# The last four blocks' normalising factors spread by GpSimd and TensorE and not through DRAM, in an eight-slot software pipeline

**Profile.** One profiled execution on the slowest core, in us unless ns is written; L12 is line 12 of the kernel. 1 busy time (PEld: TensorE's weight loads), 2 busy tenths in 40 slices (PEclk: granted clock), 3 DMA queues, 4 the chain that ended last, 5 costly groups with the idle time before them and its releaser, 6 DMA issues.

```text
span 809.8 us, 14745 instructions
## 1 busy us (share of the span) xinstructions
PE 743.5 (92%) x3403; PEld 455.0 (56%) x3403; DVE 653.4 (81%) x1123; ACT 471.5 (58%) x811; POOL 148.9 (18%) x94
## 2 busy tenths in 40 slices
PE   7799999899999999999999999999999849999960
PEld 7798888788888733444444443444444316556530
DVE  5866999999952678888888888888888748888888
ACT  5326566345444576666666666565666426888860
POOL 0000000000000012322323232323223300009900
PEclk9989999999999999999999999999999958999995
DMA  9886665556666525544344444444444316007988
GB/s 382 270 323 160 162 163 155 133 143 164 165 160 163 146 79 152 148 127 149 133 143 130 144 131 145 135 143 136 141 141 133 105 47 278 1 0 269 418 337 350
DMA packets 66218, 137.77 MB, mean 170 GB/s; under 512 B 15632, under 2 KB 15760, under 8 KB 64912
## 3 DMA queue, kind: packets, MB, share of 16 engines
q1 hardware_dynamic: 66192, 137.48, 52.8%
HBM read 103.62 MB, written 33.82 MB: 170 GB/s over the span
## 4 chain that ended last, share of the span: by engine, by line
PE 67%; DVE 15%; issue 7%; SPq 4%; DMA 3%; ACT 2%; POOL 1%; DVEq 0%; ACTq 0%; POOLq 0%
PE bank_h L1106 16%; PE bank_h L1147 13%; PE bank_o L1162 13%; PE bank_h L1201 10%; PE bank_w L1155 7%; DVE arena L707 4%; DVE conv_acc L707 3%; PE bank_y L1137 3%; PE bank_t L1129 3%; SPq L355 2%; DVE bank_h L992 1%; PE bank_w L1075 1%; DVE arena L324 1%; DVE field L769 1%; DMA arena<-in_taps 1%
## 5 line engine op out<-in xcount | busy, mean ns | idle before, releaser
L1106 PE MATMUL bank_h<-field,arena 128*128 (+1 forms) x1024 | 224.2, 380 | 4.3 <-ACT arena L566 3.7
L1106 PEld LDWEIGHTS bank_h<-field,arena 128*128 128x128 f32 x1024 | 193.1, 189 | 34.5 <-issue 5.9
L511 POOL TENSOR_TENSOR arena<-t_var,half 128x8 f32<-128x8 f32 x64 | 105.2, 1643 | 546.4 <-DVE t_var L910 546.4
L620 ACT ACTIVATE arena<-bank_h,b_all 128x1024 f32<-128x1024 f32 x128 | 136.4, 1132 | 0.0
L1147 PE MATMUL bank_h<-y_t,w_c 64*128 64x512 f32 x512 | 127.3, 616 | 0.8 <-ACT arena L620 0.8
L563 ACT ACTIVATE field<-bank_h,dwb 128x256 f32 (+1 forms) x128 | 61.1, 477 | 111.9 <-PE bank_h L1106 111.9
L1162 PE MATMUL bank_o<-arena,w_s 128*64 128x512 f32 x512 | 124.0, 605 | 0.0
L634 ACT ACTIVATE arena<-bank_t 128x512 f32<-128x512 f32 x64 | 38.2, 597 | 132.5 <-DVE t_sum L926 132.5
L992 DVE SCALAR_TENSOR_TENSOR bank_h<-field,bn,bank_h 128x256 f32<-128x256 f32 (+1 forms) x228 | 94.5, 464 | 16.7 <-PE bank_h L1201 15.0
L1155 PE MATMUL bank_w<-arena,w_diag 128*128 128x512 f32 x128 | 76.5, 681 | 11.8 <-DVE arena L938 6.8
L959 DVE SCALAR_TENSOR_TENSOR arena<-bank_o,cols,arena 128x512 f32<-128x512 f32 x64 | 48.1, 751 | 39.8 <-PE bank_o L1162 39.8
(11 more groups left out here) (121 smaller groups left out, 840.5 us busy)
## 6 DMA issues: line engine op xcount, KB each, us to landing
arena<-in_taps SPq DMA_DIRECT2D x256, 137.0 KB, 2.9
arena<-in_x_blocks SPq DMA_DIRECT2D x64, 256.0 KB, 2.8
t_dram<-arena SPq DMA_DIRECT2D x64, 256.0 KB, 2.9
arena<-r_dram SPq DMA_DIRECT2D x128, 128.0 KB, 2.9
field<-in_xa SPq DMA_DIRECT2D x6, 2080.0 KB, 16.2
arena<-t_dram SPq DMA_DIRECT2D x24, 512.0 KB, 6.2
out<-arena SPq DMA_DIRECT2D x24, 512.0 KB, 4.1
field<-in_xa SPq DMA_DIRECT2D x4, 1040.0 KB, 8.0
```

What stands on the lines that cost most here:

```text
L511: pool.tensor_tensor(r, t_var[:, (k - 5) % 4, :].rearrange("p (t g) -> p t g", g=2), half[:].rearrange("p (t g) -> p t g", g=2), ALU.pow). ...
L620: nc.scalar.activation(hidden[:, kk % 2, q, :], bank_h[q][:], ACT.Gelu_apprx_tanh, bias=b1_all[:, q:q + 1]).then_inc(gelu_done, 1)
L1106: last = pe.matmul(conv_out[j], tap_ring[:, j, s * TAP_STEP:s * TAP_STEP + P], shifted(s)[:, 2 * m:2 * m + 2, c, 0:ROWS2], start=(s == 0), ...
```

**Old kernel.**

| what | value |
|---|---|
| time, median of 3 runs | 811.07 us |
| the profiled execution | 811.61 us, its span 809.8 us |
| busy: PE, DVE, ACT, POOL | 92%, 81%, 58%, 18% of the span |
| mean granted TensorE clock of the core | 0.962 of full speed |
| wait for the read back of the factors on the chain that ended last | 4.07 us from 645.50, 3.15 us from 655.25 |
| copy of `bank_w` out by ScalarE (L646), mean | 715 ns |

**Reference program.**

```python
x = x + conv_ref(_ln_c(x), ...)          # layer norm over channels, 7x7 depthwise conv, layer norm, MLP 64-256-64
t = _to_tokens(x)                         # (4, 256*64, 64)
t = t + ffn_ref(_ln_t(t), W, V, gamma, beta)
x = _from_tokens(t, x)

def _ln_t(v, eps=1e-05):
    m = jnp.mean(v, axis=-1, keepdims=True)
    s = jnp.var(v, axis=-1, keepdims=True)
    return (v - m) / jnp.sqrt(s + eps)

# in ffn_ref, seen as (32, 1024, 64):
Wx = jnp.einsum('bti,hi->bth', x, W)
flat = Wx.reshape(B * T, H)
mean, var = jnp.mean(flat, axis=0), jnp.var(flat, axis=0)
Wx = ((flat - mean) * jax.lax.rsqrt(var + BN_EPS) * gamma + beta).reshape(B, T, H)
def step(yt, wx_t):
    yt = jax.nn.sigmoid(wx_t + yt @ Vt)
    return (yt, yt)
```

**Modification.** For blocks 60 to 63 (`DIRECT` on), GpSimd multiplies the factors, broadcast over 64 columns, by ones into a tile of 128 x 512, TensorE transposes this tile in four pieces into `bank_y`, and VectorE multiplies the block by `bank_y`. The turn by VectorE and both DMAs through DRAM are left out for these blocks. The pipeline has two slots less: slot 67 does the product of blocks 59, 60 and 61, slot 68 that of 62, slot 69 that of 63. In slots 66 to 69 ScalarE copies `bank_w` out in the same slot and not in the next.

```diff
-        LAST = BLOCKS + 8
+        LAST = BLOCKS + 6
+        DIRECT = BLOCKS - 4
+        AT_END = {66: [58], 67: [59, 60, 61], 68: [62], 69: [63]}
...
 # SyncE
                 n = u - 6
-                if has(n):
+                if has(n) and not direct(n):
                     sp.wait_ge(r_turned, n + 1)
...
                 n = u - 7
-                if has(n):
+                if has(n) and not direct(n):
                     kk = (k - 7) % 4
-                    if not has(n + 1):
+                    if direct(n + 1):
                         sp.wait_ge(t_normed, n - 1)
...
 # GpSimd, behind the power
+                    if direct(n):
+                        pool.wait_ge(r_ready, n + 1)
+                        if direct(n - 2):
+                            pool.wait_ge(r_spread, n - 2 - DIRECT + 1)
+                        to = y_scaled[:, n % 2, :].rearrange("p (t g c) -> p t g c", t=BT, g=2)
+                        pool.tensor_tensor(to, r.unsqueeze(3).to_broadcast([P, BT, 2, C]),
+                                           ones[:].rearrange("p (t g) -> p t g", g=2).unsqueeze(3).to_broadcast([P, BT, 2, C]),
+                                           ALU.mult).then_inc(r_widened, 1)
...
 # ScalarE
-                keep_done()
+                for n in [] if at_end(u - 1) else wx_blocks(u - 1):
+                    keep_done(n)
...
+                for n in wx_blocks(u) if at_end(u) else []:
+                    keep_done(n)
...
 # VectorE
+                def normalise(n):
                     kk = ring(n, k, T_RING)
                     dve.wait_ge(t_stored[kk], (n // T_RING) * 16 + 16)
-                    dve.wait_ge(r_in[kk % 2], (n // 2) * 32 + 32)
-                    dve.tensor_tensor(t_tiles[kk], t_tiles[kk], r_wide[:, kk % 2, :], ALU.mult).then_inc(t_normed, 1)
+                    if direct(n):
+                        dve.wait_ge(r_spread, n - DIRECT + 1)
+                    else:
+                        dve.wait_ge(r_in[kk % 2], (n // 2) * 32 + 32)
+                    factors = bank_y[:] if direct(n) else r_wide[:, kk % 2, :]
+                    dve.tensor_tensor(t_tiles[kk], t_tiles[kk], factors, ALU.mult).then_inc(t_normed, 1)
...
+                wx_now = wx_blocks(u)
+                if len(wx_now) == 1 and has(u - 5):
+                    normalise(wx_now[0])
...
+                if len(wx_now) == 1:
+                    if not has(u - 5):
+                        normalise(wx_now[0])
+                    see_wx(wx_now[0])
+                elif wx_now:
+                    normalise(wx_now[0])
+                    for before, n in zip(wx_now, wx_now[1:]):
+                        normalise(n)
+                        see_wx(before)
+                    see_wx(wx_now[-1])
...
 # TensorE
+            def turn_factors(n):
+
+                pe.wait_ge(r_widened, n - DIRECT + 1)
+                if direct(n - 1):
+                    pe.wait_ge(t_normed, n)
+                for t in range(BT):
+                    last = pe.transpose(bank_y[:, t * P:(t + 1) * P], y_scaled[:, n % 2, t * P:(t + 1) * P], ident[:])
+                last.then_inc(r_spread, 1)
...
-                n = wx_block(u)
                 if has(u - 2):
                     up(u - 2, k % 2, 1)
                 if has(u - 3):
                     down(u - 3, (k - 3) % 2)
-                if has(n):
+                for n in wx_blocks(u):
+                    if direct(n):
+                        turn_factors(n)
                     wx(n, ring(n, k, T_RING))
                 if has(u - 4):
                     turn_block(u - 4, (k - 4) % T_RING)
```

More of the change, by code:

```diff
@@ L230, in build @@
         r_in = [sem(f"r_in{k}") for k in range(2)]
-        r_zeroed = sem("r_zeroed")
+        r_zeroed, r_widened, r_spread = sem("r_zeroed"), sem("r_widened"), sem("r_spread")
         y_scaled_ready, y_turned, y_t_ready = sem("y_scaled_ready"), sem("y_turned"), sem("y_t_ready")
@@ L260, in build, with at_end, wx_blocks, direct @@
         LATE_SUM, LATE_VAR, LATE_ROOT, LATE_INVERSE = 2, 3, 4, 5
-        def wx_block(u):
-            return u - 8
+        def at_end(u):
+            return isinstance(u, int) and u in AT_END
+        def wx_blocks(u):
+            if at_end(u):
+                return AT_END[u]
+            return [u - 8] if has(u - 8) else []
         def ring(n, k, size):
             return (n if isinstance(n, int) else k) % size
+        def direct(n):
+            return isinstance(n, int) and n >= DIRECT
         def slots(eng, body):
@@ L621, in gelu, with keep_done @@
                                          bias=b1_all[:, q:q + 1]).then_inc(gelu_done, 1)
-                def keep_done():
-                    n = wx_block(u - 1)
-                    if has(n):
-                        m, t2 = block_cols(n)
-                        act.wait_ge(wx_seen, n + 1)
-                        keep_wx(bank_w, m, t2).then_inc(wx_kept, 1)
+                def keep_done(n):
+                    m, t2 = block_cols(n)
+                    act.wait_ge(wx_seen, n + 1)
+                    keep_wx(bank_w, m, t2).then_inc(wx_kept, 1)
                 n = u - 5
@@ L649, in _ @@
             slots(act, blocks)
-            keep_last = block_cols(BLOCKS - 1)
-            act.wait_ge(wx_seen, BLOCKS)
-            keep_wx(bank_w, *keep_last).then_inc(wx_kept, 1)
             nc.scalar.activation(act_scrap[:], ident[:, 0:1], ACT.Sigmoid)
@@ L932, in blocks, with see_wx @@
                     mean_square(var, t_mean2)
-                n = wx_block(u)
-                if has(n):
+                def normalise(n):
                     kk = ring(n, k, T_RING)
                     dve.wait_ge(t_stored[kk], (n // T_RING) * 16 + 16)
-                    dve.wait_ge(r_in[kk % 2], (n // 2) * 32 + 32)
-                    dve.tensor_tensor(t_tiles[kk], t_tiles[kk], r_wide[:, kk % 2, :], ALU.mult).then_inc(t_normed, 1)
+                    if direct(n):
[4 more added lines that the diff above has]
+                    dve.tensor_tensor(t_tiles[kk], t_tiles[kk], factors, ALU.mult).then_inc(t_normed, 1)
+                def see_wx(n):
+                    dve.wait_ge(wx_done, n + 1)
+                    dve.bn_stats(bn_parts[:, bass.ds(n, 1), :].rearrange("p a s -> p (a s)"), bank_w[:]).then_inc(
+                        wx_seen, 1)
+                wx_now = wx_blocks(u)
+                if len(wx_now) == 1 and has(u - 5):
+                    normalise(wx_now[0])
                 if has(var_block):
```

**Outcome.** Run time stayed within half a per cent, up by 0.3%.

The changed kernel takes 814.21 us (median of 15 runs), the kernel before 811.47 us in as many runs beside it: a ratio of 1.003, 95% interval 1.0019 to 1.0041. It is slower by 2.7 us, a small loss but clear of the noise. The profiled execution took 814.77 us, its span is 813.0 us, where the kernel before had 809.8.

The account below looks back on a forecast made before the run. A chain through single buffers behind the last full slot was taken as the bound, not an engine's rate. Its terms ended the statistics about 670.2 against 665.72 us, 4.5 us lost, about 815.5; predicted 815.2 us, range 811.0 to 817.2.

Parts of the forecast that it names:

- the chain through single buffers: Behind the last full slot: a chain through single buffers bounds the kernel, not an engine's rate; bank_w is one bank.
- the last block is turned only behind the three products: Last long slot: TensorE does blocks 59, 60, 61 first, so block 63 is turned by 659.7 us, before by 648.34.
- each of the three merged blocks takes 5.2 us: Blocks 59 to 61 through bank_w: product 2.05, transposes about 0.9, normalising 0.7, statistics 0.7, copy 0.75; 5.2 us a block.
- the 4.5 us summed: End of block 63's statistics: about 670.2 us against 665.72 before, so 4.5 us lost.
- The chain behind the last block's turn: Block 63 from its turn at 659.7 us through sums, power, widening, transposes, product and statistics, with handovers to about 670.2.
- The way to the other side: Added transposes keep TensorE at full speed: 3.8 us a block, statistics end near 664.6, time 810 us; faster given 0.10.
- the recurrence behind: The stretch behind the last statistics: the recurrence there was forecast not to change.

**Why the prediction was right, and where its sizes were off.**

The forecast was 815.2 us and slower, the time is 814.21. It was counted from 811.07 us, so a loss of 4.1 us was forecast; 2.7 us were measured, against 811.47 us for the kernel before.

The main cause is the order in the new long slot. The changed kernel puts the products of blocks 59, 60 and 61 in one slot, ahead of the turn and the sums of the last block, 63. On that turn hang its variance, its power on GpSimd and its factors. The last block's turn went from 647.28 to 657.28 us, 10.0 us later, and its power from 651.51 to 661.13, 9.6 us later. Behind the power 6.6 us are given back, by the new route and because no other block is left ahead of the last one. So 3.0 us are lost in the trace and 2.7 in the times. With the new route kept and one block a slot, as before the change, the kernel takes 805.56 us, 0.9925 of the kernel before (0.9911 to 0.9939). With the changed kernel's slots kept, and the last block's turn and sums and block 59's statistics moved up, it takes 807.96 us (0.9959, 0.9943 to 0.9975).

The stretch from block 58's product to the last statistics separates route, slots and clock. It took 24.5 us before and 27.6 after. With matmuls added that only keep TensorE busy it took 22.6 and 23.6, and with the new route and one block a slot, at the high clock without such matmuls, 17.9. In these three the mean clock from 642 to 660 us is 1.00. So at one clock, by one trace of each, the route is worth 4.7 us and merging the slots costs 5.7; the low clock adds the other 2.1 us of the loss. That the order costs time apart from the clock is also seen where the last block's turn and sums were moved up: that kernel's stretch was 21.5 us at a mean clock of 0.79 from 640 to 670 us, shorter than the 23.6 us at 0.90 of the changed kernel with the added matmuls.

Point by point:

- That the chain through single buffers bounds this stretch and not an engine's rate: right for the buffers, though the chain also holds TensorE's own products, which the low clock lengthens from 1.10 to 2.05 us. Writing two of the four last products to another, free bank let products start 0.05 us behind their data and not 1.5 us, and brought the kernel to 0.9996 of the kernel before.
- That the last block is turned only behind the three products: right, the turn was forecast to end by 659.7 us and ended at 658.34. But the prediction named TensorE's order alone. With the turn moved up on TensorE alone it was over by 649.44 us and its sum still began at 659.52, behind block 61's statistics, because VectorE's own program held it; the stretch from block 58's product to the last statistics stayed at 27.2 us against 27.6. The order has to be changed on both engines and, for the square, on ScalarE.
- That each of the three merged blocks takes 5.2 us, with its product at 2.05 us: the mis-sized term. From block 59's product to block 60's it was 5.22 us, but from there to block 61's 3.89 us. Block 60's product ran in 1.10 us and not in 2.05, since the granted clock had come back to the higher of its two levels, 2.4 GHz; the mean from 650 to 666 us was 0.70 and not 0.50. So the turn ended 1.4 us earlier than forecast, and that is nearly all of the difference between the 4.5 us summed and the 3.0 in the trace.
- The chain behind the last block's turn: 10.5 us were forecast (659.7 to 670.2) and 10.4 measured (658.34 to 668.73), but the sum is not sound. The terms listed add up to 10.74 us without any handover, so the end should have been put at 670.4 or later. It came out because the widening took 1.04 us and not 1.4, the sums up to the power 2.8 and not 3.15, and the handovers filled that up; this agreement is luck in part.
- The way to the other side, that the added transposes keep TensorE at full speed and the time comes to 810 us: it happened in part only, with a mean clock of 0.70. With matmuls added that keep TensorE busy, the changed kernel takes 810.88 us, near the price, and the blocks follow each other at 3.8 us as forecast (650.55 to 654.38). The same filling speeds up the kernel before to 809.88 us, so it does not turn the comparison round: the last stretch is 23.6 us against 22.6. About 2 of the 3 us lost are what the low clock adds to the longer chain; near the high clock 1 us is left, by one trace of each kernel, and the times do not separate the two.
- That the recurrence behind does not change: right, 144.3 us from the last statistics to the end against 144.1.

Three of the forecasts made for the experiments missed in size, as they priced products at the low clock that ran at the high one. One block a slot with the new route was forecast to gain 1.7 us and gained about 6; moving the last block's sums up, 2 us and gained 6.1 in the trace; the second bank, 1.6 us and gained 2.8 in the trace. What brings the high clock back is not settled by the wait before a product. In the kernel with one block a slot, TensorE was idle 2.48 us before block 59's product, and that product ran in 1.13 us; in the changed kernel it was idle 3.64 us and the product took 2.08. But in the kernel before it took 1.87 us after a wait of only 2.88. The Trainium skill, in "TensorE: Matmul & The Clock Gate", section "What's actually happening", says that the throttled level is the default and that activity releases it; the kernels with the added matmuls agree, the changed one and the one before, with a mean clock of 0.93 and 1.00 from 650 to 666 us against 0.70 and 0.50.

Of the 9.7 us between the changed kernel's stretch and the one with one block a slot, 4.0 go with the matmuls that keep TensorE busy (27.6 to 23.6). Open is how the other 5.7 divide between the order of the last block's sums, the order of block 59's statistics and the one bank; they work on each other, and were not all tried together, nor each at one clock.

**What to carry to other kernels.**

When the drain of a software pipeline is folded into fewer slots, find the instruction of the last block on which the longest chain hangs, and put it ahead of the merged work in the program of every engine that it passes; moving it on one engine alone gave nothing here. Fewer slots are no gain by themselves where buffers are single: time the chain of one block through product, statistics and copy. Price such a chain at both clock levels, since small changes in it moved its products between 1.10 and 2.08 us here.

**What the runs showed of the hardware.**

- The length of the wait before a product does not tell the clock that the product gets in a nearly idle stretch. With the same wait of 3.55 us before block 59's product, that product took 1.37 us with the last block's sums moved up on all engines, 1.13 us with the second bank and 1.12 us with the turn moved up on TensorE alone; in the changed kernel it took 2.08 us after a wait of 3.64, and in the kernel before 1.87 us after 2.88. One trace of each was read, and what decides it stays open.
- GpSimd and VectorE slow each other in some pairs of operations. In the changed kernel VectorE's 128x8 operation on line 920 has a median of 0.17 us and took 0.95 us at 643.65, while GpSimd widened a tile from 643.54 to 644.58; GpSimd's power took 2.02 us and not 1.64 at 645.75, while VectorE normalised block 59 from 645.58 to 646.27:

```profile
643.54 1.04 POOL L528 TENSOR_TENSOR arena<-arena,ones 128x512 f32<-128x512 f32 x1
...
643.65 0.95 DVE L920 SCALAR_TENSOR_TENSOR t_var<-t_sum 128x8 f32<-128x8 f32 x1
...
645.75 2.02 POOL L521 TENSOR_TENSOR arena<-t_var,half 128x8 f32<-128x8 f32 x1 [1.17 <-DVE t_var L926]
```

  Block 60's normalising, which takes its factors from PSUM, ran beside a widening at 649.36 and neither took longer (0.69 and 1.04 us). The Trainium skill, in "GPSIMD Engine Reference", section "Specifications", states that GpSimd's SBUF interfaces are shared with VectorE, with contention where VectorE has two SBUF inputs. Both rows agree with that, as the operation on line 920 reads `t_sum` twice and the normalising of block 59 reads two tiles of SBUF.
- GpSimd's multiplication of 128x512 with both inputs broadcast takes 1.04 us, and its addition of 128x1024 in the last stage 2.52 us: 2.0 against 2.5 ns an element of a partition. Whether the broadcast, the operation or the size makes the difference was not tried.
